# Graph network layer: the source rows of 24 half groups are made from a table in SBUF by matrix products instead of being gathered

## The diff under test

For 24 of the groups from 24 on, one of the two halves is no longer gathered. Its 512 source rows are picked out of the projected table, which still lies in SBUF (`both_out`; node 98 p + n is on partition p). 49 products of the table's node pairs with a one-hot matrix of 128x512 (which partition?) offer two nodes' features at a time; VectorE keeps, for each edge, the one whose place in the partition is that of the edge; a second product with `fold` adds what was kept into one PSUM bank. With one more product for the place a half takes 50 of them, 1200 in all. Each group from 24 on issues eight, behind its own products on TensorE and behind its own work on VectorE, so that they reach up to group 173. `q_ps[1]` becomes the bank of the made half and two banks of `xg_ps` those of the offered nodes, so from group 20 on transposed rows have two banks in place of four. VectorE's loop of groups is unrolled, and of the 20 chunks that are fetched ahead for the next stage 13 are fetched later, from group pair 91 on.

```diff
+NODES_OF_P = N_PAD // P
+PAIRS_OF_P = NODES_OF_P // 2
+MADE = 24
+MADE_FROM = 24
+A_GAP = 2
+A_GROUP = A_GAP * TILES
+PLACE_AT, PICK_AT = 40, 30
+A_HALF = PAIRS_OF_P + 1
+PRODUCTS = MADE * A_HALF
+TWO_BANKS_FROM = 20
...
+def at_product(n):
+    if n == 0:
+        return 0, None
+    half, i = divmod(n - 1, A_HALF)
+    if half == MADE - 1:
+        return half, i
+    if i == PLACE_AT:
+        return half + 1, None
+    return half, i - (i > PLACE_AT)
...
+            two_nodes_ps = [xg_ps[2][:], xg_ps[3]]
+            made_ps = q_ps[1][:].rearrange("p b w -> p (b w)")
...
             @blk.gpsimd
...
+                def all_groups(general):
+                    for g in range(SHARED_GATHERS, GROUPS):
+                        if g in MADE_IN and not general:
+                            gather(g, FULL, p_table, (1 - MADE_IN[g] % 2,))
+                        else:
+                            gather(g, FULL, p_table)
...
             @blk.tensor
...
+                    if not general and size is FULL and g >= MADE_FROM:
+                        for n in range(A_GROUP):
+                            product((g - MADE_FROM) * A_GROUP + n)
+
+                def product(n):
+
+                    if n >= PRODUCTS + A_GAP:
+                        return
+                    if n >= PRODUCTS:
+                        add_kept(MADE * PAIRS_OF_P - 2 + n - PRODUCTS)
+                        return
+                    half, i = at_product(n)
+                    if n >= 2:
+                        pe.wait_ge(taken, TAKEN + n - 1)
+                    if i is None:
+                        pe.wait_ge(picked, PICKED + half + 1)
+                        pe.matmul(two_nodes_ps[n % 2], first_node[:], one_of_p[half % 2], start=True, stop=True).then_inc(offered, 1)
+                    else:
+                        block, b = divmod(i, PAIRS)
+                        pe.matmul(two_nodes_ps[n % 2], both_out[block][:, b, 1], one_of_p[half % 2], start=True, stop=True).then_inc(offered, 1)
+                        k = half * PAIRS_OF_P + i
+                        if k >= 2:
+                            add_kept(k - 2)
+
+                def add_kept(k):
+                    half, i = divmod(k, PAIRS_OF_P)
+                    h = half % 2
+                    if i == 0 and half >= 2:
+                        pe.wait_ge(z_copied, used_in(half - 2) + 1)
+                    pe.wait_ge(taken, TAKEN + product_of(k) + 1)
+                    mm = pe.matmul(made_ps[h * F:(h + 1) * F, :], fold[:, 0:F], kept[k % 3], start=(i == 0), stop=(i == PAIRS_OF_P - 1))
+                    if i == PAIRS_OF_P - 1:
+                        mm.then_inc(half_made, 1)
...
             @blk.vector
...
+                def pick(half):
+
+                    at = half % 2
+                    v.wait_ge(row_in, ROWS_IN + 16 * (half + 1))
+                    if half >= 2:
+                        v.wait_ge(offered, OFFERED + product_of((half - 1) * PAIRS_OF_P - 1) + 1)
+                    v.tensor_copy(src_row[at], src_int[at]).then_inc(steps, 1)
+                    v.wait_ge(steps, STEPS + half * 2 + 1)
+                    v.tensor_scalar(above, src_row[at], first_node[:, 0:1], None, ALU.is_ge).then_inc(steps, 1)
+                    v.wait_ge(steps, STEPS + half * 2 + 2)
+                    v.scalar_tensor_tensor(one_of_p[at], src_row[at], next_node[:], above, ALU.is_lt, ALU.mult).then_inc(picked, 1)
+
+                def take(n):
+                    if n >= PRODUCTS:
+                        return
+                    half, i = at_product(n)
+                    if half < MADE - 1 and i == PICK_AT:
+                        pick(half + 1)
+                    v.wait_ge(offered, OFFERED + n + 1)
+                    if i is None:
+                        v.scalar_tensor_tensor(place[half % 2], src_row[half % 2], second[:], two_nodes_ps[n % 2], ALU.subtract, ALU.subtract).then_inc(taken, 1)
+                    else:
+                        if i == 0:
+                            v.wait_ge(taken, TAKEN + (0 if half == 0 else 1 + (half - 1) * A_HALF + PLACE_AT) + 1)
+                        k = half * PAIRS_OF_P + i
+                        v.scalar_tensor_tensor(kept[k % 3], place[half % 2], float(2 * i), two_nodes_ps[n % 2], ALU.is_equal, ALU.mult).then_inc(taken, 1)
...
                     v.wait_ge(z_copied, g + 1)
                     v.bn_stats(stats[:, bass.ds(g, 1), :].rearrange("p a k -> p (a k)"), z_sb[s][:, 0:size.half]).then_inc(z_counted, 1)
...
+                    if making:
+                        for n in range(A_GROUP):
+                            take((g - MADE_FROM) * A_GROUP + n)
```

More of the change, by code:

```diff
@@ L46, with product_of, used_in @@
 REACH = Q_ROWS
+NODES_OF_P = N_PAD // P
[8 more added lines that the diff above has]
+TWO_BANKS_FROM = 20
+SHARED_GATHERS = 16
+def at_product(n):
[7 more added lines that the diff above has]
+    return half, i - (i > PLACE_AT)
+def product_of(k):
+    half, i = divmod(k, PAIRS_OF_P)
+    return 1 + half * A_HALF + i + (i >= PLACE_AT and half < MADE - 1)
+def used_in(half):
+    return MADE_FROM + -(-(product_of(min((half + 1) * PAIRS_OF_P + 1, MADE * PAIRS_OF_P - 1)) + 1 + (half == MADE - 1) * A_GROUP) // A_GROUP)
+MADE_IN = {used_in(half): half for half in range(MADE)}
 class Halves:
@@ L109, in pipeline, with build @@
         step(t, t % slots, t // slots)
-def build(nc, xt, x_nodes, src_t, src_r, dst_t, dst_r, dst_h, dst_hr, e_main,
+def build(nc, xt, x_nodes, src_t, src_r, src_rows, dst_t, dst_r, dst_h, dst_hr, e_main,
           x, w_dst, w_src, w_edges, norms, out):
@@ L201, in build @@
             stats = sb("stats", [P, GROUPS + 1, 6])
+            first_node = sb("first_node", [P, P])
+            next_node = sb("next_node", [P, 1])
+            second = sb("second", [P, 1])
+            spare = [agg[:, n * HALF:(n + 1) * HALF] for n in range(12)]
+            src_int, src_row, one_of_p, place = [b.bitcast(I32) for b in spare[0:2]], spare[2:4], spare[4:6], spare[6:8]
+            above, kept = spare[8], spare[9:12]
             x_in = [agg[:, n * PAIRS * P:(n + 1) * PAIRS * P].rearrange("p (b w) -> p b w", b=PAIRS) for n in range(BLOCKS)]
@@ L267, in build @@
             FETCH_AT = (GROUPS // S * S - 32) // 2
+            FETCHES = [*range(EARLY, EARLY + 7), *range(EARLY), *range(EARLY + 7, EARLY + C_SLOTS)]
+            FETCHES_BEFORE, LATE_AT = 7, 91
+            SRC_AT = [(MADE_FROM + (half - 1) * A_HALF // A_GROUP) // 2 for half in range(MADE)]
             COUNTED = GROUPS // S * S - S
@@ L271, in build, with xg_bank @@
             summed_up = sem("summed_up")
+            row_in, ROWS_IN = tiles_in, 2 * 16
+            picked, PICKED = places_made, 2
+            offered, OFFERED = projected, BLOCKS * B_PARTS
+            taken, TAKEN = v_copied, 2 * BLOCKS
+            steps, STEPS = prep, 13
+            half_made, HALVES_MADE = lows, 1
+            def xg_bank(g, s, general):
+                return xg_ps[s if general or (isinstance(g, int) and g < TWO_BANKS_FROM) else s % 2]
             def is_ahead(g):
@@ L304, in fetch_ahead @@
                 def fetch_ahead(n):
+                    n = FETCHES[n]
                     c = READY[n] if n < EARLY else GATED[n - EARLY]
@@ L335, in four_bases, with src_of @@
                     return bases
+                def src_of(half):
+                    after(sp, picked, PICKED + half - 1 if half > 1 else 0)
+                    at = (used_in(half) * 2 + half % 2) * HALF
+                    sp.dma_start(src_int[half % 2], src_rows[:, at:at + HALF].partition_broadcast(P)).then_inc(row_in, 16)
                 def load(j, s, bases, general):
-                    if isinstance(j, int) and FETCH_AT <= j and 2 * (j - FETCH_AT) < EARLY + C_SLOTS:
+                    if isinstance(j, int) and FETCH_AT <= j and 2 * (j - FETCH_AT) < FETCHES_BEFORE:
                         fetch_ahead(2 * (j - FETCH_AT))
-                        fetch_ahead(2 * (j - FETCH_AT) + 1)
+                        if 2 * (j - FETCH_AT) + 1 < FETCHES_BEFORE:
+                            fetch_ahead(2 * (j - FETCH_AT) + 1)
+                    if isinstance(j, int) and LATE_AT <= j and FETCHES_BEFORE + 2 * (j - LATE_AT) < EARLY + C_SLOTS:
+                        if j == LATE_AT and not general:
+                            sp.wait_ge(half_made, HALVES_MADE + MADE)
+                        for n in range(2):
+                            if FETCHES_BEFORE + 2 * (j - LATE_AT) + n < EARLY + C_SLOTS:
+                                fetch_ahead(FETCHES_BEFORE + 2 * (j - LATE_AT) + n)
+                    if not general:
+                        for half in range(MADE):
+                            if SRC_AT[half] == j:
+                                src_of(half)
                     spread_dst(j)
@@ L389, in _, with gather @@
             def _(gp):
-                def gather(g, size, table):
+                def gather(g, size, table, halves=(0, 1)):
                     s = g % S
```

(82 more changed lines are left out.)

## The computation

```python
N_NODES, N_EDGES, NODE_F, EDGE_F = 12500, 200000, 64, 41   # float32; dst is sorted, src is random

def _L0_gnn_ref(node_feats, edge_feats, src, dst, W1, b1, W2, b2, g1, bt1, g2, bt2, g3, bt3):
    total_edge = jnp.concatenate([node_feats[src], node_feats[dst], edge_feats], axis=-1)
    nbr_filter = jax.nn.sigmoid(_bn(total_edge @ W1.T + b1, g1, bt1))
    nbr_core = jax.nn.softplus(_bn(nbr_filter, g2, bt2))
    h = nbr_filter * nbr_core
    agg = jax.ops.segment_sum(h, dst, num_segments=N_NODES)
    new_node = _bn(agg, g3, bt3)
    return node_feats + new_node

x = _layernorm(x + _L0_gnn_ref(x, edge_attr_41, src, dst, W1, b1, ...), axis=-1)
```

## Where the time went without the edit

| | |
|---|---|
| time, median of 3 | 2452.39 us (2450.55 to 2453.24) |
| the profiled execution, time and span | 2454.61 us, 2452.7 us |
| mean granted TensorE clock | 0.579 of full speed |
| PE (matmul) busy | 985.3 us (40%) |
| DVE busy | 1015.2 us (41%) |
| ACT busy | 551.1 us (22%) |
| POOL busy | 1738.8 us (71%) |

### Profiler output for the unedited kernel

The page is one execution under the profiler, slowest core; times in us unless marked ns, Lnnn a source line. Parts: engine busy times, 40 slices in busy tenths (PEclk is TensorE's granted clock), DMA queues, the critical chain, the costliest instruction groups (busy, mean ns, idle before and its releaser), DMA issues. The chain is left out here.

```text
span 2452.7 us, 20099 instructions
## 1 busy us (share of the span) xinstructions
PE 985.3 (40%) x5708; PEld 434.4 (18%) x5708; DVE 1015.2 (41%) x1546; ACT 551.1 (22%) x530; POOL 1738.8 (71%) x1675
## 2 busy tenths in 40 slices
PE   5343333333333333333333333333333300577776
PEld 4111000101000000011000011010010100566662
DVE  3233322222222222223222223222223299799897
ACT  1000000000000000000000000000000098899975
POOL 7777777777777777777777777777777710688763
PEclk8655555555555555555555555555555555899998
DMA  8666455554555555554455544577754499888832
GB/s 232 158 153 163 122 125 129 122 122 122 122 122 131 129 124 121 124 122 122 124 125 125 125 121 122 153 204 202 205 122 122 105 339 389 277 295 290 275 107 105
DMA packets 247388, 398.27 MB, mean 162 GB/s; under 512 B 66782, under 2 KB 132124, under 8 KB 234736
## 3 DMA queue, kind: packets, MB, share of 16 engines
q1 hardware_dynamic: 141417, 284.10, 38.5%
q0 software_dynamic: 50048, 51.30, 11.3%
q10 hardware_dynamic: 55819, 61.63, 9.3%
HBM read 292.33 MB, written 104.56 MB: 162 GB/s over the span
## 5 line engine op out<-in xcount | busy, mean ns | idle before, releaser
L401 POOL DMA_INDIRECT rows<-p_table,src_idx x1496 | 1411.5, 943 | 456.0 <-issue 456.0
L450 PE MATMUL xg_ps<-ident,rows 128*128 128x128 f32 x564 | 246.3, 465 | 951.6 <-DMA rows<-p_table,src_idx 945.5
L577 ACT ACTIVATE z_sb<-z_ps 128x512 f32<-128x512 f32 x196 | 116.7, 596 | 1756.0 <-PE z_ps L474 1700.8
L727 DVE TENSOR_TENSOR z_sb<-z_sb,xg_ps 128x512 f32<-128x512 f32 x141 | 96.9, 687 | 984.7 <-PE xg_ps L450 956.3
L474 PE MATMUL z_ps<-into_z,with_w 128*64 128x512 f32 (+1 forms) x784 | 380.2, 1072 | 4.8 <-DMA into_z<-e_main 4.8
L450 PEld LDWEIGHTS xg_ps<-ident,rows 128*128 128x128 f32 x564 | 97.7, 186 | 1284.7 <-DMA rows<-p_table,src_idx 1041.1
L1044 POOL TENSOR_TENSOR h_buf<-h_buf,s_all 128x1536 f32<-128x1536 f32 x66 | 223.3, 3428 | 59.5 <-ACT h_buf L1015 59.5
L699 DVE TENSOR_TENSOR into_z<-d_in,node_ps 84x1024 f32<-84x1024 f32 x196 | 235.1, 1200 | 36.2 <-DMA d_in<-dst_f 36.2
L450 PE MATMUL q_ps<-ident,rows 128*128 128x128 f32 x186 | 75.7, 458 | 231.2 <-DMA rows<-p_table,src_idx 227.6
L729 DVE BATCH_NORM_STATS2 stats<-z_sb 128x512 f32 (+1 forms) x196 | 135.7, 692 | 56.8 <-DVEq L724 29.7
L1055 PE MATMUL sum_ps<-near,h_rows 128*64 128x76 f32 x3128 | 119.4, 233 | 63.5 <-DVE agg L1109 59.8
(11 more groups left out here) (150 smaller groups left out, 730.2 us busy)
## 6 DMA issues: line engine op xcount, KB each, us to landing
s_all<-edge_mem SPq DMA_DIRECT2D x102, 768.0 KB, 6.9
d_in<-dst_f SPq DMA_DIRECT2D x97, 672.0 KB
edge_mem<-z_sb ACTq DMA_DIRECT2D x97, 512.0 KB, 5.0
into_z<-e_main SPq DMA_DIRECT2D x98, 336.0 KB
near<-near_mem SPq DMA_DIRECT2D x65, 456.0 KB, 4.3
near_mem<-near_one SPq DMA_DIRECT2D x97, 304.0 KB, 3.2
rows<-p_table,src_idx POOLq DMA_INDIRECT x1496, 3.9
agg<-edge_mem SPq DMA_DIRECT2D x8, 768.0 KB, 7.7
```

Of the source, the lines that this page charges most:

```text
L401: gp.indirect_dma_start(out=to[0:size.tile, t, h, :], out_offset=None, in_=table, in_offset=bass.IndirectOffsetOnAxis(ap=which, axis=0)).t ...
L450: mm = pe.transpose(xg_ps[s][:, t * size.tile:(t + 1) * size.tile], rows[s][0:size.tile, t, :, :].rearrange("p h f -> p (h f)"), ident[0:s ...
L577: act.activation(z_sb[s][:, 0:size.half], z_ps[s % 2][:, 0:size.half], ACT.Copy).then_inc(e_copied, 1)
L727: v.tensor_tensor(z, z, xg_ps[s][:, part], ALU.add).then_inc(z_copied, 1)
```

## Timing with the edit

New time over old: 1.4527, so slower.

The changed kernel takes 3562.81 us (median of 4, 3559.24 to 3565.12) against 2452.81 us (median of 4) before: 1.4527 times the time, 95% interval 1.4502 to 1.4552. That is 1110 us more.

A forecast was written before the change was run, and what follows sets the result against it. TensorE was to become the bound in place of GpSimd's gathers, at 15.8 us a group against 9.98; 150 x 5.8 = 870 us more gave 3320 us. It predicted 3310 us, range 2900 to 3420 us.

The forecast's parts named there:

- What the change takes away: On GpSimd's gather path: 96 gathers at 1.248 us removed, 120 us, giving nothing once TensorE is the bound.
- The clock: On TensorE in the groups: the clock goes to 1.00, as under 80% load, from 0.50 at 35% busy.
- The narrow product: On TensorE: a lone product with 64 output columns costs no less than one with 128, 0.86 us for 512 columns.
- The step that failed: On TensorE: each pair of offered and adding product costs two times 0.86 us, so eight pairs take 13.7 us a group.
- The four transposes: On TensorE in each group: the four transposes add about 0.9 us at clock 1.00.
- The group's own products: On TensorE in each group: its own two products add half of 1.98 us at clock 1.00.
- The 0.2 us of waits for VectorE: On TensorE in each group: 0.2 us of waits, as VectorE's 8 x 0.69 us plus its 3 us fits.
- 15.8: TensorE's predicted us per group, 15.6 us of work plus 0.2 us of waits, against 9.98 us before.
- 3320 us: Time of the whole kernel that the predicted terms gave, with 150 x 5.8 = 870 us more.
- the case that a narrow product costs half: On TensorE: a lone 64-column product takes 0.43 us, a group 12.2 us and about 0.9 us of waits: 2920 us.

## Review

### Why the prediction had the way right and the size wrong

The prediction was that TensorE would become the bound and the kernel slower, 3310 us with a range of 2900 to 3420. It took 3562.8 us, outside the range.

**What the change takes away.** It was counted as 96 gathers at 1.248 us, 120 us, and that holds: with the products and takes left out and all else of the change in place the kernel took 2334.0 us, 120.3 us below the kernel before on the same chip. It was also said that these 120 us would give nothing once TensorE is the bound. That holds too: with all 96 gathers put back beside the products the kernel took 3561.1 us against 3562.8 us.

**The main cause.** 1200 offered products and 1176 adding ones go to TensorE, mostly sixteen of them in each of 150 groups, and each is a pass of 512 columns of float32 data. TensorE is busy 100 of 100 us there, at clock 1.00 (2.4 GHz), and a group takes 17.72 us against 9.98 us. The products with VectorE's takes cost 1229 us, the difference between the changed kernel and the one without them (3562.8 and 2334.0 us), while VectorE is half idle. Most of that is the plain time of the products: with offered and adding products of one width, both wide or both narrow, the kernel still took 3217.0 or 3193.2 us, 883 or 859 us more than without them.

**The clock.** It was expected at the upper level, since the kernel before had 1.00 in a stretch with 80% load and 0.50 at 35%. The trace after shows 1.00 from 300 to 2800 us. The Trainium skill says the same in "TensorE: Matmul & The Clock Gate" (Why this matters for your kernels): a TensorE that is kept busy without breaks runs at full speed. The trace agrees.

**The narrow product.** The prediction took a product with 64 output columns to cost as much alone as one with 128, 0.86 us, from two that ran beside each other in 1.98 us at half clock; with the offered products split into narrow ones it took 0.85 us with hardly anything beside it, and products of the two halves ran at once (starts at 1506.20 and 1506.28 us). The Trainium skill has the second part in "TensorEngine Tiling (Array Packing)" (Key Properties): tiles of the array work independently. The trace agrees.

**The step that failed.** A pair of an offered and an adding product was sized at twice 0.86 us, 1.71 us, from products of one width, 128 columns, that follow each other. Here 128 and 64 columns alternate, and a pair takes 2.06 us: 0.35 us more. A group pays it seven times and a part of it once more, 2.5 us in all, or 375 us in 150 groups. The traces show where it goes. Between products of one width the weights of the next are loaded during the one ahead (in the last stage of the kernel before a load starts at 2418.34 us for a product at 2418.75 us); behind a change of width they are loaded only when the one ahead is over, and a wide product takes 1.05 us until the next starts, a narrow one 1.01 us. The extra 0.19 and 0.15 us are about as long as a load (0.19 and 0.14 us), but not all of it is one: a product whose own weights were loaded ahead took 0.96 us up to a change of width, so about 0.1 us goes at its end. Two runs show that the change of width is the cause. With the adding products widened to 128 columns and every wait kept, a pair took 1.71 us and the kernel 3217.0 us; with the offered products split in halves of 64 columns and the result kept, a pair took 1.71 us and the kernel 3193.2 us. So 346 to 370 us of the loss went with the changes of width. The rival, that the hand-over between TensorE and VectorE costs this time, would have left both at 3560 us. What happens inside the array at a change is not shown. The Trainium skill states in "TensorEngine Tiling (Array Packing)" (Key Properties) that "Changing tiling mode (not just tile) drains the TensorE", which is in keeping with these rows: no load was seen to overlap across a change, and about 0.1 us goes even where the load was hidden.

**The smaller terms.** The four transposes took 0.49 us, not 0.9; the 0.47 us of one alone at half clock had been halved and taken four times, but in a run each starts before the one ahead is recorded as over. The group's own products and the last adding one took 1.86 us, about the 1.85 counted for them (0.99 + 0.86). The 0.2 us of waits for VectorE did not show: no idle time of TensorE was recorded, and with offered and adding products of one width, every wait kept, a pair took the 1.71 us that two products need. All products but that last one take 0.96 + 14.41 = 15.37 us in place of 12.9 (fifteen at 0.86), 2.5 us more. So a group comes to 15.8 + 2.5 - 0.4 - 0.2 = 17.7 us, and 17.72 is what the timeline shows. 150 groups give 1161 us; 1110 us were measured. Of the 51 us between, about 23 come back behind the last product, where three groups take 3.3, 1.6 and 1.6 us in place of 9.98 each, because their rows had been gathered ahead. Another 25 us come from 23 groups in which an offered product has no adding product behind it: they take 16.5 to 16.9 us. That closes the sum but for 3 us. It also says how the misses added up: the changes of width were worth 375 us, terms counted too high took back 90 us (0.6 us a group), and these 48 us came off as well, so that 3320 us become about 3557 us.

**The other side.** The range reached down to 2900 us for the case that a narrow product costs half. It left only 110 us upwards, although none of the rows behind it timed a narrow product next to a wide one. The 2.5 us a group that were missing, 375 us in all, are more than that.

### What to carry to other kernels

Work that is moved to an engine because it has idle time has to be priced in that engine's time for one step of the loop: here eight pairs at 2.06 us were put into a gap of 9.98 us less the group's own work, to save at most 1.248 us per gather. Price a sequence from rows of the same sequence, because a duration that was read between equal neighbours need not hold between unequal ones. If narrow and wide products alternate on TensorE, make them of one width, even by computing columns that nobody needs: the wider adding product was 0.35 us a pair faster than the narrow one.

### What the hardware showed that had not been expected

Alternating products of 128 and of 64 output columns, 512 columns wide and float32, took 1.05 and 1.01 us each at clock 1.00, where products of one width took 0.86 us. Of the difference about 0.1 us goes at the end of the product ahead of the change, even when that product's own weights were loaded ahead (0.96 us in the changed kernel, 0.95 us with the adding products widened), and 0.05 to 0.1 us behind the change. It was the same whether the second product's load was released by VectorE or by nothing that the profile shows (1509.46 to 1510.51 and 1511.52 to 1512.57 us, 1.05 us each). Transposes in a run took 0.49 us for four of 128 columns at this clock, 0.12 us each.
